# Transformer layer on one core: choosing the expert on the activation, with the first attention rows taken earlier

## What was changed

The first batch's sums are inverted, and its attention rows loaded, one unit earlier; the other inverses stay in the last unit. The projection, normalisation and routing of the first step move to other slots of the last unit. Routing no longer makes a mask of refused experts. It keeps the rank of the chosen expert (8 for the first, 1 for the last), a matmul with the identity spreads it over all partitions, ScalarE copies it to SBUF, and VectorE multiplies each silu by (rank equals that of the expert in this row). The masking matmul and its table go. In a step the gates are issued earlier than their ups, and the down projection is done for pairs 0 and 1 and then for pairs 2 and 3, with the rank and the transposed rows of the next step between.

```diff
+        BANK_RANK, FIRST_RANK = BANK_GATE[0], BANK_UP[1]
...
-        FRONT = (4, 7, 8)
+        FRONT = (0, 5, 7)
...
+            def other_inverses():
+                sp.wait_ge(inv_set, 2)
...
+            step(UNITS - 2, first_attn)
+            step(UNITS - 1, other_inverses)
...
+            def reload(n):
+                b, h = divmod(n - 1, 2)
+                sp.wait_ge(attn_set, n - 2)
+                load_attn(b, h)
...
+                if i == LAST[0] + 1:
                     rsqrt3(1, 0)
...
-            def copy_refused(n):
-                act.wait_ge(refused_turned, n)
-                a.activation(refused_t[:], ps[0:EXPERTS, BANK_ROUTE, :].bitcast(BF16)[:, HALF:],
-                             ACT.Copy).then_inc(refused_t_set, 1)
+            def copy_rank(n, h):
+                act.wait_ge(rank_mm, n)
+                hold(act, hidden_set, 4 * (n - 2))
+                a.activation(rank_b[:, h, :], ps[:, BANK_RANK if n > 1 else FIRST_RANK, :], ACT.Copy).then_inc(rank_b_set, 1)
...
-                if i == FRONT[1] + 1:
+                if i == FRONT[1] + LATE:
                     copy_xn3(1, 0)
-                if i == FRONT[2] + 1:
+                if i == FRONT[2] + LATE + 1:
...
+                if u == UNITS - 2:
+                    dve.wait_ge(sums_in, 16 * (BATCH - 1))
+                    invert(0, 1)
                 if u == UNITS - 1:
                     dve.wait_ge(const_set, 4)
-                    dve.wait_ge(sums_in, 16 * (BATCH - 1))
-                    invert(0, BATCH - 1)
+                    invert(1, BATCH - 1)
...
+            for e in range(EXPERTS):
+                last = v.memset(rank_of[INNER * (e % 2):INNER * (e % 2 + 1), e // 2:e // 2 + 1], float(EXPERTS - e))
+            last.then_inc(rank_of_set, 1)
...
-                chain.link(v.tensor_reduce(first[:, h, :], hit[:, h], AX.X, ALU.max))
-                v.tensor_tensor(refused[:, h], hit[:, h],
-                                first[:, h, :, None].to_broadcast((P, TPH, EXPERTS)),
-                                ALU.not_equal).then_inc(refused_set, 1)
+                v.tensor_reduce(rank[:, h, :], hit[:, h], AX.X, ALU.max).then_inc(rank_set, 1)
...
+            def choose(n, h, pr):
+
+                n_pr = 4 * (n - 1) + pr + 1
+                dve.wait_ge(rank_b_set, n)
+                dve.wait_ge(silu_set, n_pr)
+                v.scalar_tensor_tensor(silu[:, pr % 2, :], rank_b[:, h, :], rank_of[:, pr:pr + 1],
+                                       silu[:, pr % 2, :], ALU.is_equal, ALU.mult).then_inc(chosen_set, 1)
+
             def back(n4, pr):
                 dve.wait_ge(up_mm, n4 + pr + 1)
-                dve.wait_ge(silu_set, n4 + pr + 1)
+                dve.wait_ge(chosen_set, n4 + pr + 1)
...
-                if n == 3:
+                if n == 2:
                     dve.wait_ge(sums_in, 16 * BATCH)
                     invert(BATCH - 1, BATCH)
+                choose(n, h, 0)
+                choose(n, h, 1)
                 back(n4, 0)
+                if n < STEPS:
+                    route(n + 1, 1 - h)
                 back(n4, 1)
                 if n < STEPS:
-                    route(n + 1, 1 - h)
+                    weigh_rows(n + 1, 1 - h)
+                choose(n, h, 2)
+                choose(n, h, 3)
                 back(n4, 2)
                 back(n4, 3)
...
-            def turn_refused(n, h):
-                pe.wait_ge(refused_set, n)
-                turned_rows = ps[0:EXPERTS, BANK_ROUTE, :].bitcast(BF16)[:, HALF:]
+            def spread_rank(n, h):
+
+                pe.wait_ge(rank_set, n)
+                bank = BANK_RANK if n > 1 else FIRST_RANK
+                hold(pe, silu_set, 4 * (n - 1) - 1)
                 for i in range(TPH):
-                    last = nc.tensor.transpose(turned_rows[:, i * P:(i + 1) * P], refused[:, h, i, :], ident_b[:])
-                last.then_inc(refused_turned, 1)
+                    last = mm(ps[:, bank, i * P:(i + 1) * P], rank[:, h, i:i + 1].to_broadcast((P, P)),
+                              ident_b[:], start=True, stop=True)
+                last.then_inc(rank_mm, 1)
...
-            def back(n, n4, h, pr):
+            def gate(n, n4, h, pr):
                 if pr == 0:
+                    pe.wait_ge(rank_b_set, n)
                     pe.wait_ge(xs_t_set, n)
-                    pe.wait_ge(refused_t_set, n)
-                cols = slice(pr * P, (pr + 1) * P)
                 hold(pe, silu_set, n4 + pr - 1)
-                gate = ps[:, BANK_GATE[pr % 2], :]
-                mm(gate, w_g[:, cols], xs_t[:, h, :], start=True, stop=False)
-                mm(gate, shut[:, cols], refused_t[:], start=False, stop=True).then_inc(gate_mm, 1)
+                mm(ps[:, BANK_GATE[pr % 2], :], w_g[:, pr * P:(pr + 1) * P], xs_t[:, h, :], start=True, stop=True
+                   ).then_inc(gate_mm, 1)
+
+            def up(n4, h, pr):
                 hold(pe, hidden_set, n4 + pr - 1)
-                mm(ps[:, BANK_UP[pr % 2], :], w_u[:, cols], xs_t[:, h, :], start=True, stop=True
+                mm(ps[:, BANK_UP[pr % 2], :], w_u[:, pr * P:(pr + 1) * P], xs_t[:, h, :], start=True, stop=True
                    ).then_inc(up_mm, 1)
 
-            def down(n, n4):
-                pe.wait_ge(hidden_set, n4 + PAIRS)
-                hold(pe, y_set, n - 1)
-                for i in range(TPH):
-                    for pr in range(PAIRS):
+            def down(n, n4, prs):
+                if prs[0] == 0:
+                    hold(pe, y_set, n - 1)
+                pe.wait_ge(hidden_set, n4 + prs[-1] + 1)
+                for pr in prs:
+                    for i in range(TPH):
                         last = mm(ps[:, BANK_DOWN, i * P:(i + 1) * P], hidden[:, pr, i * P:(i + 1) * P],
-                                  w_d[:, pr, :], start=(pr == 0), stop=(pr == PAIRS - 1))
-                last.then_inc(down_mm, 1)
+                                  w_d[:, pr, :], start=(pr == 0 and i == 0), stop=(pr == PAIRS - 1),
+                                  skip_group_check=True)
+                if prs[-1] == PAIRS - 1:
+                    last.then_inc(down_mm, 1)
...
-            turn_refused(1, 0)
+            spread_rank(1, 0)
             turn_xs(1, 0)
             pe.wait_ge(exp_done, load_at(UNITS, 0))
-            pe.wait_ge(sum_set, 2 * UNITS)
             for n in range(1, STEPS + 1):
                 n4, h = 4 * (n - 1), (n - 1) % 2
                 more = n < STEPS
-                back(n, n4, h, 0)
+                gate(n, n4, h, 0)
+                gate(n, n4, h, 1)
                 if more:
                     turn_xn(n + 1, 1 - h)
-                back(n, n4, h, 1)
+                up(n4, h, 0)
+                gate(n, n4, h, 2)
                 if more:
                     logits(n + 1, 1 - h)
-                back(n, n4, h, 2)
-                back(n, n4, h, 3)
+                up(n4, h, 1)
+                gate(n, n4, h, 3)
+                up(n4, h, 2)
+                up(n4, h, 3)
                 if n + 2 <= STEPS:
                     project3(n + 2, h)
+                if n == 1:
+                    pe.wait_ge(sum_set, 2 * UNITS)
+                down(n, n4, (0, 1))
                 if more:
-                    turn_refused(n + 1, 1 - h)
+                    spread_rank(n + 1, 1 - h)
                     turn_xs(n + 1, 1 - h)
-                down(n, n4)
+                down(n, n4, (2, 3))
```

More of the change, by code:

```diff
@@ L160, in layer_kernel @@
         shade = sb("shade", [P, 2, P], BF16)
-        shut = sb("shut", [EXPERTS, EXPERTS * INNER], BF16)
+        rank_of = sb("rank_of", [P, PAIRS])
         ramp = sb("ramp", [P, TPH, EXPERTS])
@@ L196, in layer_kernel @@
         hit = sb("hit", [P, 2, TPH, EXPERTS])
-        first = sb("first", [P, 2, TPH])
-        refused = sb("refused", [P, 2, TPH, EXPERTS], BF16)
-        refused_t = sb("refused_t", [EXPERTS, HALF], BF16)
+        rank = sb("rank", [P, 2, TPH], BF16)
+        rank_b = sb("rank_b", [P, 2, HALF])
         weight = sb("weight", [P, 2, TPH])
@@ L271, in layer_kernel @@
         tanh_set = sem("tanh_set")
-        refused_set = sem("refused_set")
-        refused_turned = sem("refused_turned")
-        refused_t_set = sem("refused_t_set")
+        rank_of_set = sem("rank_of_set")
+        rank_set = sem("rank_set")
+        rank_mm = sem("rank_mm")
+        rank_b_set = sem("rank_b_set")
         xs_set = sem("xs_set")
@@ L280, in layer_kernel @@
         silu_set = sem("silu_set")
+        chosen_set = sem("chosen_set")
         hidden_set = sem("hidden_set")
@@ L413, in first_attn @@
                 load_attn(0, 1)
+            def other_inverses():
+                sp.wait_ge(inv_set, 2)
                 for b in range(1, BATCH - 1):
                     store_inverse(b)
-            for u in range(UNITS - 1):
+            for u in range(UNITS - 2):
                 step(u)
@@ L425, in _ @@
             store_inverse(0)
-            step(UNITS - 1, first_attn)
```

(36 more changed lines are left out.)

## What the kernel has to compute

```python
def attention(x):
    q, k, v = split(x @ Wq.T + bq), split(x @ Wk.T + bk), split(x @ Wv.T + bv)
    scores = jnp.where(causal, q @ k.T / sqrt(8), NEG)
    out = softmax(scores) @ v
    return merge(out) @ Wo.T + bo

def experts(x):
    logits = x @ gate_w.T
    rw = sigmoid(max(logits, -1)); sel = argmax(logits, -1)
    for e in range(8):
        xs = x * (rw * (sel == e))[:, None]
        out = out + (xs @ w_up[e].T) * silu(xs @ w_gate[e].T) @ w_down[e].T
    return out

x = x + attention(layernorm(x))
x = x + experts(layernorm(x))
```

## The kernel as it stood

| what | value |
|---|---|
| time, median of 3 runs | 563.52 us (563.22 to 566.83) |
| profiled execution, its own time | 562.29 us |
| its span in the profile | 560.6 us |
| TensorE matmul busy (PE) | 533.4 us, 95% |
| TensorE weight load busy (PEld) | 234.5 us, 42% |
| VectorE busy (DVE) | 449.8 us, 80% |
| ScalarE busy (ACT) | 385.0 us, 69% |
| GpSimd busy (POOL) | 211.2 us, 38% |
| share of TensorE in the chain that ended last | 70% |
| share of VectorE in it | 18% |

### One profiled run, no edit

One profiled execution on the slowest core, in us unless ns is written; L12 is line 12 of the kernel. 1 busy time (PEld: TensorE's weight loads), 2 busy tenths in 40 slices (PEclk: granted clock), 3 DMA queues, 4 the chain that ended last, 5 costly groups with the idle time before them and its releaser, 6 DMA issues.

```text
span 560.6 us, 12273 instructions
## 1 busy us (share of the span) xinstructions
PE 533.4 (95%) x4674; PEld 234.5 (42%) x4674; DVE 449.8 (80%) x668; ACT 385.0 (69%) x771; POOL 211.2 (38%) x393
## 2 busy tenths in 40 slices
PE   8559899999999999999999999999988999999996
PEld 6324434333343333433434334334223555666553
DVE  6938899999999999999999999999924655655631
ACT  7224688898998998988989899899886322222221
POOL 5577264443363444533544346314142111111100
PEclk9769999999999999999999999999999999999999
DMA  6151122320211511102232021120030112121000
GB/s 174 30 168 52 37 64 73 111 66 10 65 37 36 168 28 57 56 18 69 80 104 68 10 66 42 43 69 10 7 100 4 48 56 62 56 58 57 19 20 19
DMA packets 27866, 32.45 MB, mean 58 GB/s; under 512 B 4384, under 2 KB 21280, under 8 KB 27808
## 3 DMA queue, kind: packets, MB, share of 16 engines
q1 hardware_dynamic: 27664, 31.28, 19.2%
q10 hardware_dynamic: 144, 0.39, 0.2%
HBM read 20.26 MB, written 11.01 MB: 56 GB/s over the span
## 4 chain that ended last, share of the span: by engine, by line
PE 70%; DVE 18%; ACT 4%; POOL 3%; issue 2%; DMA 2%; ACTq 1%; POOLq 0%; DVEq 0%
PE ps L1062 19%; PE ps L1046 13%; PE ps L1003 8%; DVE top_p L825 7%; DVE top_p L827 6%; PE ps L1115 6%; PE ps L1123 5%; PE ps L1112 5%; ACT prob L681 4%; DVE top_p L820 3%; PE ps L1013 3%; PE ps L947 2%; PE ps L938 2%; PE ps L1113 2%; PE ps L1021 1%
## 5 line engine op out<-in xcount | busy, mean ns | idle before, releaser
L681 ACT ACTIVATE prob<-ps 128x512 f32<-128x512 f32 (+2 forms) x640 | 307.5, 560 | 41.6 <-PE ps L1046 36.8
L827 DVE TENSOR_REDUCE top_p<-ps 128x2 f32<-128x1024 f32 x192 | 223.6, 1217 | 5.4 <-PE ps L1013 1.8
L1046 PE MATMUL ps<-q_rows,k_rows 51*128 51x512 bf16 (+3 forms) x768 | 168.9, 328 | 2.7 <-ACT prob L681 1.4
L1062 PE MATMUL ps<-prob,v_all 128*9 128x512 f32 (+3 forms) x1536 | 156.8, 488 | 0.7 <-ACT sum_sb L672 0.4
L581 POOL TENSOR_SCALAR_AFFINE_SELECT prob<-prob 128x512 f32<-128x512 f32 x128 | 81.4, 636 | 184.8 <-ACT prob L681 183.0
L1003 PE MATMUL ps<-k_rows,q_rows 48*128 48x512 bf16 (+2 forms) x896 | 130.7, 305 | 8.9 <-DMA k_rows<-split_parts 6.9
L1046 PEld LDWEIGHTS ps<-q_rows,k_rows 51*128 51x128 bf16 x768 | 52.4, 93 | 135.4 <-ACT prob L681 120.0
L825 DVE TENSOR_REDUCE top_p<-ps 128x4 f32<-128x1024 f32 x64 | 76.4, 1214 | 3.5 <-PE ps L1013 3.3
L1003 PEld LDWEIGHTS ps<-k_rows,q_rows 48*128 48x128 bf16 x896 | 42.8, 94 | 45.3 <-issue 15.5
L724 ACT ACTIVATE prob<-ps 128x512 f32<-128x512 f32 x32 | 19.1, 597 | 56.0 <-PE ps L1113 56.0
L903 DVE TENSOR_TENSOR prob<-ps,prob 128x512 f32<-128x512 f32 x32 | 22.1, 690 | 36.9 <-PE ps L1115 36.9
(11 more groups left out here) (90 smaller groups left out, 430.1 us busy)
## 6 DMA issues: line engine op xcount, KB each, us to landing
split_parts<-part SPq DMA_DIRECT2D x6, 768.0 KB, 5.1
q_rows<-split_parts SPq DMA_DIRECT2D x31, 96.0 KB
k_rows<-split_parts SPq DMA_DIRECT2D x31, 96.0 KB
value_sums<-sum_sb SPq DMA_DIRECT2D x128, 18.0 KB
x_sb<-x SPq DMA_DIRECT2D x8, 256.0 KB, 4.5
qk<-value_sums SPq DMA_DIRECT2D x8, 256.0 KB, 3.6
qk<-inverse_sums SPq DMA_DIRECT2D x8, 256.0 KB, 3.8
out<-y SPq DMA_DIRECT2D x8, 256.0 KB, 2.3
```

What stands on the lines that cost most here:

```text
L681: a.activation(prob[:, i % NB, g0:g0 + heads, 0:cols], ps[:, load_at(u, n) % 3, 0:heads * cols].rearrange("p (s t) -> p s t", s=heads), AC ...
L827: return v.tensor_reduce(top_p[:, place, qt, s:s + 3:2], banks, AX.X, ALU.max)
L1046: last = mm(ps[:, l % 3, m * cols:(m + 1) * cols], k_rows[rows, k, s + m, j * P:(j + 1) * P], q_rows[rows, k, s + m, c * HALF + q0:(c + 1) ...
L1062: last = mm(ps[32 * g:32 * g + HD + 1, BANK_V, q0:HALF], v_all[:, b, j, first_head + g, :], prob[:, i % NB, g, 0:n], start=(j == 0), stop= ...
```

## A guess before measuring

TensorE was taken to set the pace behind the attention units. Seven steps gave -9.0 us, the last step -2.4 us, the last attention unit about -1 us: -12.4 us, 563.5 to 551.1 us; predicted 551 us, range 547.5 to 556.

## On the chip

Change in run time: -2.9%.

The changed kernel takes 548.85 us (median, 547.18 to 551.19) against 565.17 us (563.22 to 567.9) of the kernel before in the same comparison: ratio 0.971, 95% interval 0.965 to 0.977, faster. The forecast was 551 us.

The account below looks back on a forecast made before the run.

Parts of the forecast that it names:

- a step loses 1.28 us by the mask: Expert steps: taking the masking matmul out of each gate saves TensorE 0.32 us four times, 1.28 us a step.
- The rank in place of the turned mask, taken as even: Expert steps: four transposes become four matmuls that spread the rank, at no gain or loss of TensorE time.
- I see no wait of TensorE: Expert steps: VectorE, at roughly 12 of 14.3 us, never holds up TensorE, as gates are issued early.
- VectorE's load: Expert steps: four choosing passes add about 2.7 us a step, bringing VectorE to roughly 12 of 14.3 us.
- a choosing pass: Expert steps on VectorE: each pass over 128x512 costs like the multiplication of that size, 0.69 us.
- The rival: Expert steps: late choosing makes VectorE pace at about 16 us, 0.4 us more in each of eight, 567 us; no separate chance.
- The last step: Step 8: 1.28 us saved by the masks and 1.1 us by down's shorter wait, -2.4 us together.
- The wait of down: Last step: the 1.61 us wait of down's weight loads goes, less some 0.5 us for choosing, -1.1 us.
- The front: Last attention unit: of ScalarE's 2.56 us wait about 1 us returns, less the cost of a reciprocal in a busier unit.
- 9.0 us were forecast: Seven expert steps before the last: the total saving, -9.0 us.

## Looking back

### Why the prediction was right in the sum and wrong in its terms

**The main cause: the masking matmul.** Leaving out that matmul alone, with nothing in its place (no expert is shut out then) and everything else as before, shortens a step from 15.65 to 13.57 us and takes the kernel from 567.1 to 552.3 us (ratio 0.974); from the first gate to the end it takes 111.0 us, as the changed kernel does (111.1 us; 126.1 us before). Behind the first gate all the rest of the change gives and takes amounts that cancel; what it does ahead of the first gate is not shown.

**The step that was mis-sized: a step loses 1.28 us by the mask.** That was the mask's own share of the chain, 0.32 us four times. It was 2.08 us. The chain of the kernel before shows what was left out, a gate pair, its mask and the up pair behind it (start us, us, what):

```profile
481.73 0.86 PE ps L1112 x2
482.59 0.32 PE ps L1113
482.91 1.05 PE ps L1115 x2
```

Gate and up are like pairs of matmuls with different times. With the mask left out the up pair took 0.86 us too, so each mask cost 0.32 us itself and 0.19 us behind it. With the mask kept but its operands made 128 rows high by zeros, the mask took 0.22 us, the up pair 0.86 us, a step 14.43 us and the kernel 558.6 us in place of 567.1 us. So 1.22 us of the 2.08 us came of operands only 8 rows high between full ones.

**The rank in place of the turned mask, taken as even.** It was 0.24 us a step better: the step took 13.57 us before the change with the mask left out, and 13.33 us after it with the choosing left out, and TensorE waits in neither of these middle steps. Turning a mask of 8 columns and the rows behind it stood in the chain before with

```profile
477.26 0.32 PE ps L1098 x4
477.57 0.58 PE ps L938 x4
```

and spreading the rank over full columns, with the same rows behind it, in the chain after with

```profile
518.50 0.22 PE ps L1128 x4
518.72 0.44 PE ps L966 x4
```

The rows differ by the same 0.24 us. It looks like the cost behind the mask once more, but no run changes the width of these tiles alone, so the cause is not shown.

**"I see no wait of TensorE" on VectorE.** Wrong, by 0.53 us a step. With choosing left out of the changed kernel the step falls from 13.86 to 13.33 us, and the stretch from the first gate to the end from 111.1 to 107.9 us. VectorE's load was forecast well (12 of 14.3 us; 11.35 of 13.86 us measured), and so was a choosing pass (0.69 us; 0.74 us measured). What was missed is that load is not the question but the row of dependences: projection, residual, normalisation and turning for step n+2 go through VectorE and GpSimd and come back to TensorE, and choosing pushed them back until their end met the place where TensorE wants them. Without choosing VectorE stood ready for the projection in six steps, with it in one. Of the 0.53 us, 0.31 us is TensorE's idle time, and 0.22 us is that the four transposes behind the wait took 0.66 us in the chain, against 0.44 us where there was no wait. The three terms close: 15.65 - 2.08 - 0.24 + 0.53 = 13.86 us.

**The rival, each choosing pass meeting GpSimd's multiplications until VectorE paces the step (567 us).** It came true in a small way, at another pass than named. The change also loads the attention rows of each later step ahead of the stores (`reload` in its diff), so GpSimd multiplies them right behind its own square root, and that is when VectorE normalises (timeline of the kernel after, VectorE and GpSimd):

```profile
479.28 2.06 DVE L765 TENSOR_SCALAR xn<-x_sb,moments,rstd 128x128 f32<-128x128 f32 x4 [1.48 <-POOL rstd L477]
```

```profile
479.21 1.27 POOL L599 TENSOR_TENSOR rest<-qk 128x512 f32<-128x512 f32 x1
```

Before, the same four passes took 1.11 us, and the multiplication ran at another time. The longest single pass was 1.29 us against 0.35 us before. The Trainium skill's page "SBUF — State Buffer", section "SBUF: two separate sides", says that GpSimd and VectorE, where its instruction runs in a two-port mode or has two inputs in SBUF, share a pair of ports which one of them holds for its whole instruction. The pass that is longer by 0.94 us beside a multiplication of 1.27 us agrees; in which mode it ran, no run here shows.

It takes both to make the wait. Without choosing, the four passes were as long (2.06 us), and TensorE did not wait for them in the middle steps. With choosing, but where no multiplication runs beside them, they took 1.11 us, and TensorE turned their rows without a wait (timeline and chain of the changed kernel):

```profile
520.88 1.11 DVE L765 TENSOR_SCALAR xn<-x_sb,moments,rstd 128x128 f32<-128x128 f32 x4 [1.48 <-POOL rstd L477]
```

```profile
522.67 0.44 PE ps L966 x4
```

So the earlier loading has a part in the 0.53 us. No run puts the loading back alone.

**The last step, forecast at -2.4 us: 1.28 us for the masks and 1.1 us for the wait of down.** It was about -3.2 us (17.3 to 14.1 us from its first gate): four masks at 0.52 us in place of 0.32 us are the difference. The wait of down for the last product, 1.61 us in its weight loads, fell to 0.24 us as forecast. With the order of before and down in one part the changed kernel took 554.5 us (ratio 0.978 against 0.971) and 115.9 us from the first gate to the end, so gates ahead of ups and down in two parts are worth 4.8 us there. About 1 us of that needs no choosing: with only the mask left out of the kernel before, the last step still took 15.2 us against 14.1 us after. The rest goes with choosing: in the order of before down waits for the last product in every step, 5.6 us in all, and with only the mask left out it waits once, 0.8 us.

**The front (first projection, normalisation and routing at other slots), forecast at about 1 us.** Not shown. With the attention rows, projections and routing back at their old places the changed kernel took 549.6 us (ratio 0.969 against 0.971), no difference. The wait of ScalarE that was to shrink stayed where it was: 2.56 us for the first routing before, 2.40 us after, now for scores that stand behind the logits and the second projection on TensorE. And the tanh taken behind the last slot made the first turned rows of step 1 come 1.1 us late. How much of the 1.75 us by which the first gate came later is the front's own stays open, since the granted clock of that unit fell at other places in each trace.

**Why the sum held.** In part by luck, through errors of both signs: in the two traces 11.85 us were won from the first gate to that of the last step where 9.0 us were forecast, about 3.2 us in the last step for 2.4 us, and 1.75 us were lost ahead of the first gate instead of 1 us won, together 13.3 us for a forecast 12.4 us. The range of 547.5 to 556 us held the 548.85 us; its middle was right for a part of the reasons only.

### What to carry to other kernels

Price a matmul to be removed by what stands behind it too: compare like matmuls in the chain, and a pair that is longer behind a narrow operand (1.05 against 0.86 us here) shows the rest of the cost. If a narrow matmul must stay between full ones, filling its operands with zeros up to the full height can already pay, here 8.5 us of 567 us (ratio 0.978 to 0.988) without another change. When work moves from the engine that paces to one with slack, follow the row of dependences through it and not its busy share alone.

### What the runs showed of the hardware that was not expected

- An 8-row BF16 matmul of 512 columns took 0.32 us of the chain and made the FP32 pair behind it 0.19 us longer; with 128 rows, 0.22 us and nothing.
- Four transposes to 8 rows and the four FP32 ones behind them took 0.32 + 0.58 us; four full matmuls of the same columns, 0.22 + 0.44 us.
- In the last attention unit the granted clock fell to 0.50 at different times in different executions: it stood there at 412 to 415 us after, at 430 to 433 us with the front put back, and not at all in the profiled execution before. The kernel with only the mask left out has the same instructions up to the first gate as the kernel before: there the clock was 0.50 at 412 to 418 us and again at 433 to 436 us, and the first gate came at 439.4 us in place of 434.5 us. Eight projecting matmuls took 2.08 us for 1.14 us at the lower clock. In the list of the runs of before, a mean granted clock of 0.984 goes with a span of 560.6 us, and 0.970 with 565.4 to 568.0 us.
